# When a tile of x is asked for in the projection: one tile ahead, or as soon as its buffer is free

### What is the reference?

```python
x = L0_attn_x                                   # (1, 4096, 256)
xn = _layernorm(x, axis=-1)
q = jnp.einsum('bld,dhe->blhe', xn, Wq)
k = jnp.einsum('bld,dhe->blhe', xn, Wk)
v = jnp.einsum('bld,dhe->blhe', xn, Wv)
a = jnp.einsum('bqhd,bkhd->bhqk', q, k) / Dh ** 0.5
a = jax.nn.softmax(jnp.where(mask, a, NEG_INF), axis=-1)
x = x + jnp.einsum('blhe,hed->bld', jnp.einsum('bhqk,bkhd->bqhd', a, v), Wout)
```

### What does the change do?

The load of tile i+2 no longer stands at the head of iteration i. Tiles 2 and 3 are asked for before the loop, each behind the apply that frees its buffer; within iteration i the load of tile i+4 stands directly behind the apply of tile i+2, ahead of the last step and store of tile i. The buffers, the waits of a load and everything else stay as they are.

```diff
     maxima = [u for u in MAXIMA if u[0] < LEAD]
-    order = [("load", 0), ("load", 1), ("stats", 0), ("apply", 0), ("turn", 0, 0), ("turn", 0, 1), ("stats", 1), ("apply", 1)]
+    order = [("load", 0), ("load", 1), ("stats", 0), ("apply", 0), ("load", 2), ("turn", 0, 0), ("turn", 0, 1), ("stats", 1), ("apply", 1), ("load", 3)]
     done = turned = 0
...
     for i in range(NT):
-        if i + 2 < NT:
-            order.append(("load", i + 2))
         step(("q", i, 0))
         step(("q", i, 1), ("rest", i, 0))
         step(("v", i, 0), ("rest", i, 1), ("store", i, 0))
...
         step(("q", i, 3), ("rest", i, 2))
         if i + 2 < NT:
             order.append(("apply", i + 2))
+            if i + 4 < NT:
+                order.append(("load", i + 4))
         step(("v", i, 1), ("rest", i, 3), ("store", i, 1))
```

### What does the profiler show before the change?

One profiled execution on the slowest core, in us unless ns is written; L12 is line 12 of the kernel. 1 busy time (PEld: TensorE's weight loads), 2 busy tenths in 40 slices (PEclk: granted clock), 3 DMA queues, 4 the chain that ended last, 5 costly groups with the idle time before them and its releaser, 6 DMA issues. The chain is left out here.

```text
span 2542.9 us, 37820 instructions
## 1 busy us (share of the span) xinstructions
PE 2349.5 (92%) x13660; PEld 1025.6 (40%) x13660; DVE 1898.4 (75%) x4142; ACT 1442.8 (57%) x2852; POOL 281.9 (11%) x406
## 2 busy tenths in 40 slices
PE   5779999999999999999999999983899888899898
PEld 3442333333333433333333333322444444566455
DVE  4678898888888889998888988601455555788675
ACT  2333777777777776777777777771111111576553
POOL 3221000000000001000000000001011110000453
PEclk8887999999999999999999999996899999999999
DMA  4562210001101103110000000002110100000001
GB/s 143 175 191 77 58 40 27 10 11 32 32 7 33 37 22 94 33 32 11 2 10 12 6 5 5 6 9 79 35 40 25 49 25 1 1 2 1 1 26 42
DMA packets 93678, 91.89 MB, mean 36 GB/s; under 512 B 10416, under 2 KB 80960, under 8 KB 93504
## 3 DMA queue, kind: packets, MB, share of 16 engines
q1 hardware_dynamic: 93504, 89.62, 11.6%
HBM read 55.37 MB, written 33.82 MB: 35 GB/s over the span
## 5 line engine op out<-in xcount | busy, mean ns | idle before, releaser
L807 DVE TENSOR_REDUCE mx<-ps 128x1 f32<-128x512 f32 (+3 forms) x2176 | 1234.4, 635 | 148.5 <-PE ps L667 145.9
L764 ACT ACTIVATE pb<-ps 128x512 f32<-128x512 f32 (+3 forms) x2304 | 1086.7, 587 | 433.5 <-PE ps L704 431.3
L704 PE MATMUL ps<-qb,kb 98*128 98x512 bf16 (+3 forms) x2304 | 797.8, 364 | 12.1 <-ACT pb L764 5.0
L667 PE MATMUL ps<-kb,qb 96*128 96x512 bf16 (+3 forms) x2176 | 753.0, 367 | 28.6 <-DVE mx L807 27.9
L719 PE MATMUL ps<-pb,vb 128*32 128x512 f32 (+2 forms) x4608 | 515.7, 565 | 0.8 <-POOL pb L849 0.8
L704 PEld LDWEIGHTS ps<-qb,kb 98*128 98x128 bf16 x2304 | 218.5, 97 | 391.0 <-ACT pb L764 226.7
L667 PEld LDWEIGHTS ps<-kb,qb 96*128 96x128 bf16 x2176 | 207.5, 98 | 353.3 <-DVE mx L807 202.3
L979 PE MATMUL ps<-w_e,xt_c 128*128 128x512 f32 x512 | 242.8, 623 | 21.9 <-ACT xt_c L1093 21.9
L849 POOL TENSOR_SCALAR_AFFINE_SELECT pb<-pb 128x512 f32<-128x512 f32 x128 | 81.2, 634 | 1452.9 <-ACT pb L764 1452.9
L719 PEld LDWEIGHTS ps<-pb,vb 128*32 128x32 f32 x4608 | 120.5, 109 | 236.2 <-issue 138.1
L979 PEld LDWEIGHTS ps<-w_e,xt_c 128*128 128x128 f32 x512 | 98.1, 199 | 139.5 <-issue 108.4
(11 more groups left out here) (257 smaller groups left out, 1857.8 us busy)
## 6 DMA issues: line engine op xcount, KB each, us to landing
qb<-q_parts SPq DMA_DIRECT2D x192, 64.0 KB, 2.6
kb<-k_parts SPq DMA_DIRECT2D x192, 64.0 KB, 2.8
v_ones<-v_a SPq DMA_DIRECT2D x8, 1024.0 KB, 5.6
vb<-v_ones SPq DMA_DIRECT2D x32, 256.0 KB, 3.4
attn_sums<-ob SPq DMA_DIRECT2D x32, 256.0 KB, 2.2
q_parts<-part SPq DMA_DIRECT2D x24, 256.0 KB, 4.5
k_parts<-part SPq DMA_DIRECT2D x24, 256.0 KB, 2.7
x_a<-in_L_attn_x SPq DMA_DIRECT2D x8, 512.0 KB, 4.5
```

Of the source, the lines that this page charges most:

```text
L667: pe.matmul(ps[:, bank, 0:wide], qb[0:KROWS, n % QSLOTS, j, s * P:(s + 1) * P], kb[g % 2][0:KROWS, j, b * T:b * T + wide], start=True, sto ...
L704: pe.matmul(ps[:, u % SSLOTS, o:T], kb[g % 2][0:SROWS, j, c * P:(c + 1) * P], qb[0:SROWS, n % QSLOTS, j, o:T], start=True, stop=True).then ...
L764: act.activation(pb[:, q % PSLOTS, j, o:T], ps[:, u % SSLOTS, o:T], ACT.Exp).then_inc(sem["probs"], 1)
L807: dve.tensor_reduce(mx[:, n % 2, j, s, at:at + 1], ps[:, bank, 0:wide], AX, ALU.max).then_inc(sem["max_used"], 1)
```

### How fast was the old version?

| | us |
|---|---|
| median of 3 runs | 2548.16 |
| lowest, highest | 2547.36, 2548.8 |
| the profiled execution, its time | 2544.62 |
| the profiled execution, its span | 2542.9 |

### What was expected?

The prediction took VectorE's five waits for late x to bound the projection, with TensorE nearly the limit afterwards. Terms: 20 + 9.5 - 1.5 = 28 us, 2548 - 28 = 2520; it predicted 2519 us, range 2508 to 2532.

### What happened to the run time?

Run time went down by 1.4%.

| | before, us | after, us |
|---|---|---|
| median | 2548.48 (4 runs) | 2514.01 (4 runs) |
| lowest, highest | 2547.36, 2553.83 | 2512.97, 2516.63 |
| span of the profiled execution | 2542.9 | 2514.9 |

The kernel became faster: the ratio is 0.9862, with a 95% interval from 0.9845 to 0.9879, which is 34.5 us by the medians (31 to 40 us by the interval). Every compute engine executes the same instructions in the same order as before; only SyncE's queue differs.

What follows compares the result with a forecast made beforehand.

Steps and rivals of the forecast that it cites:

- VectorE's waits for a late x: Projection: five waits before the statistics, 39.9 us together, lie on the path; all should go, though not all their time is gained.
- x stood behind the tile's stores and the loads that wait for them: SyncE's queue in the projection: x requested at 78.59 us, its statistics start at 83.33, after VectorE idled 7.62 us.
- 9.5 us for the first wait: Before 60.38 us: of a 13 us wait, matmuls still ahead and late keys hold back 3 to 4, leaving about 9.5.
- 20 us for four tiles: Projection, 60.38 to 156.48 us: four tiles at some 19 us instead of 23 to 26 save about 20 of 96.
- the third term: Packing tile 5 closer to tile 6 gives back 1 or 2 us, entered in the sum as 1.5.
- The delay at the first maxima: Projection matmuls still ahead and first maxima, whose keys land near 58 us, hold back 3 to 4 us.
- the tile of 19 us: Projection: TensorE, busy 16.6 to 18.2 us per tile, becomes nearly the limit; a tile takes some 19 us.
- The other side: DMA share rises from about 0.6 to 0.8, late loads stall TensorE and VectorE at the maxima: 2556 us; slower, chance 0.02.

### Why was the prediction right, and where its sum was off?

- **The cause.** The prediction said that VectorE's waits for a late x lie on the path of the projection. The runs show it. VectorE waited for x five times before, 39.9 us together, and not once after; the projection with its maxima ended at 191.24 us in place of 223.64. With only the first request moved forward the kernel took 0.9958 of its time (0.9939 to 0.9977) and the other four waits stayed at 26.2 us; with only the later ones moved it took 0.9921 (0.9894 to 0.9947) and only the first wait stayed, at 14.15 us. So the kernel became faster by the waits that are gone, less some 8 us that came back as waits for TensorE and ScalarE: 32.4 us in the profile, 34.5 us by the medians, with 31 to 40 us as the interval.

- **Why x was late.** The prediction read it from SyncE's queue: x stood behind the tile's stores and the loads that wait for them. It left at 78.59 us, although its buffer had been free since 41.9, and its wait ended at 83.33. The transfer itself was not the trouble: from issue to landing an x took 4.5 us (median) before and 3.9 after, a difference that can't make waits of 5 to 13 us. The Trainium skill says in "DMA: Bandwidth & Descriptors", section "Anatomy of one DMA — SWDGE (gpsimd) path", that a semaphore wait happens on the issuing sequencer, and that the DMA engines don't wait on semaphores. The trace agrees: in the kernel before, SyncE's queue stood until 68.54 us for the store of k, and the 17 stores and loads from there to 78.50 us went out ahead of this x. What the prediction didn't name is that this closed a loop: the store of k waits for work that VectorE does behind the statistics, the statistics wait for x, and the next x stood behind that store. One round, from the statistics at 83.33 us, was 8.2 us to the store of k, 11.6 us to the next request and 4.0 us to the next statistics, 23.8 us in all. This, and neither engine's work, was the length of a tile before.

- **How early.** With x of tile i+3 asked for at the head of iteration i, behind the same block of stores and loads but one round sooner, the kernel took 0.9877 of its time before (0.9839 to 0.9915), as with the change (0.9862). What counted was that x had landed, not its place ahead of the stores.

- **The sum.** The prediction had three terms: 9.5 us for the first wait (13 us less 3 to 4 for the keys of the first maxima), 20 us for four tiles shortened to 19 us each, and 1.5 us given back when tile 5 comes closer to tile 6; 28 us in all. The trace has 32.4 us at the end of the maxima: the statistics of tile 3 came 11.9 us earlier (the 13.0 us of the wait less 1.1 us that the statistics of tile 2 started later in this execution, 37.29 against 36.11 us), the four tiles behind them took 75.6 us in place of 96.1, 20.5 us less, and from the statistics of tile 7 to the end of the maxima it took 67.13 us in place of 67.16, so the third term is zero. The delay at the first maxima is real: VectorE waits 5.05 us for TensorE there, and from the statistics of tile 3 to there it takes 11.5 us instead of 6.9. That the keys hold it is argued from their timing (TensorE's first work on them began 2.5 us after their last issue, and such a load took 2.9 us to land, a median) and not shown by a run. With only the first request moved forward, the maxima ended 10.0 us earlier, near the predicted 9.5. But it lies inside the first of the four tiles, which took 21.3 us, and the 20 us for the four tiles left no room for it.

- **The step that was mis-sized.** It is the tile of 19 us, taken from TensorE's busy time at a low clock. With only the later requests moved, where the first maxima waited 0.7 us only and the clock was 1.00 in the last three tiles, the four took 15.2, 18.2, 17.1 and 17.3 us, 67.9 in all: 28.2 us less than before, at least the whole of the four waits of 26.9 us, where the prediction had 20. The maxima ended 25.9 us earlier, as the first wait had grown. That the four tiles of the change still came to 19 us on average is luck: the first two were longer (21.3 and 19.9 us, with the delay at the first maxima and a clock of 0.92 and 0.91), and the last two (17.1 and 17.3) were shorter than predicted.

- **The rest of the distance.** The prediction said 2519 us, 1 us under its own sum, and the median is 2514.01. Of the 5 us, the terms above make 4.4. The rest is less than what the last 800 us of the kernel, which are the same in both, differ from one execution to the next (804 to 812 us).

- **TensorE's clock.** The prediction read TensorE's 16.6 to 18.2 us of work a tile from a stretch with the granted clock at 0.86, and put the tile at 19 us for that reason. Without TensorE's long gaps the clock rose to 1.00 in the last two of the four tiles, TensorE was busy for 16.4 and 16.1 us and the tiles took 17.1 and 17.3 us; in the first two it stood at 0.92 and 0.91. In the kernel before, the clock was not the limit: with filler matmuls in TensorE's gaps it rose from 0.86 to 0.96, the waits for x stayed at 41.5 us, and the time was the same (0.9991, from 0.9976 to 1.0005). The Trainium skill says in "TensorE: Matmul & The Clock Gate", section "HAM oscillation — how this bites in real kernels", that waits for DMA let the clock fall so that the work behind them starts at the low level. The trace of before agrees for its long gaps, in which TensorE waited for VectorE and VectorE for x:

```profile
86.34 1.01 PE L667 MATMUL ps<-kb,qb 96*128 96x512 bf16 x2 [6.84 <-DVE mx L807]
87.15 3.62 PE L633 MATMUL ps<-xt_a,w_qkv 128*128 128x512 f32 x4
```

The two matmuls of one unit of q, four instructions in the trace, took 3.62 us behind this gap, and take 1.88 at full clock. It cost nothing there: VectorE was busy from 83.33 to 99.6 us all the same. Shorter gaps are another matter, told in the last section.

- **The other side.** Late loads through a fuller DMA were named as the way to a slower kernel. The DMA share did rise, from 0.57 over the four tiles to 0.89, 0.78, 0.71 and 0.63 in the four tiles, and the loads of q and k still took 3.6 and 2.9 us to land (medians; 4.2 and 2.9 before). It didn't happen.

- **What stays open.** The first maxima still wait 5 us, by the timing for the keys of tile 0. Putting four transfers that fill rows of the key buffer with ones behind these keys didn't shorten it (11.6 us from the statistics to the first maximum, against 11.5), since SyncE had room for them while it waited to store k. Whether loading the keys ahead of q would, was not tried. What set the granted clock in the first two of the four tiles is open too.

### What carries over to other kernels?

A load that waits for nothing but a free buffer shouldn't stand in a queue behind transfers that wait for this tile's results: read from the issuing queue's timeline when the load left, and compare it with when its buffer came free. If those transfers wait for work that itself stands behind this load's data, the queue closes a loop, and its round is the length of the iteration (23.8 us here), whatever the engines could do. Move it only far enough that it lands before its use; here one round earlier was as good as the earliest place, within the spread of its four runs. When a chain is summed from intervals between landmarks, take each delay from the interval in which it lies, once.

### What did the runs show of the hardware that had not been expected?

- With no wait for x left to hide it, the level of TensorE's clock goes along with the time. Two kernels that differ only in where x is requested, neither with a wait for x, ran the same two tiles in 21.28 and 19.89 us at a granted clock of 0.92 and 0.91, and in 19.15 and 18.20 us at 1.00; a third, with the transfers of ones moved, took 19.96 and 18.20 us at 1.00. Of the clock's two levels, 1.2 and 2.4 GHz, the two matmuls of one unit of q, four instructions, took up to 3.75 us where it was low and 1.88 at the upper.

- For gaps of 2 to 3 us, the idle time just before didn't tell which level comes. In the kernel with the change TensorE had stood idle for 2.63 us, and the next unit of q was slow; in the one with the transfers of ones moved it had stood idle for 2.99 us, and the unit was fast. First the one, then the other:

```profile
59.33 0.60 PE L680 MATMUL ps<-kb,qb 96*128 96x128 bf16 x4 [2.63 <-issue]
...
59.93 3.34 PE L633 MATMUL ps<-xt_a,w_qkv 128*128 128x512 f32 x4
```

```profile
58.88 0.39 PE L681 MATMUL ps<-kb,qb 96*128 96x128 bf16 x4 [2.99 <-issue]
...
59.22 1.94 PE L634 MATMUL ps<-xt_a,w_qkv 128*128 128x512 f32 x4
```

All of these are single profiles, and what set the level in each was not tested.

- An fp32 matmul of 128x256 is two instructions in the trace, 0.44 us together: 56 of them, for 28 in the program, ran 12.30 us at full clock.
